# 259 bf16 products that nobody reads on TensorE, in 61 places where it waits, and other PSUM banks for the transposed weights

## The chip, the cores and the metric

One core of a Trainium2 chip. The metric is the device time of one execution in microseconds (us), the median over several runs. TensorE (PE) has a clock with two levels, 1.2 and 2.4 GHz; the profile lists the clock granted in each stretch as a share of full speed. VectorE is DVE, ScalarE is ACT, GpSimd is POOL, SyncE is SP.

## The reference

x and ctx are 128 x 64 x 128 floats: 8192 tokens of 128 channels. Two layers follow each other, each an attention and a channel mix, every one added to its input:

```python
# layer 0, attention (mLSTM, 4 heads of 32, sequences of 64)
log_D = where(causal, cs[s] - cs[t], -inf) + igate[t]
D = exp(log_D - max(log_D, axis=-1))
C = (q @ k.T / sqrt(32)) * D
h = (C / (max(|sum(C)|, exp(-max_log_D)) + 1e-6)) @ v     # then a layernorm per head
# layer 0, ffn: the input is quantised, y = (x_q @ weight_fp8.T) * scales + bias
# layer 1, attention over a window around a learned position p = S * sigmoid(v_p . tanh(W_p q))
a = softmax(q @ W_a.T @ c.T) * exp(-(s - p)**2 / (2 * sigma**2))
# layer 1, channel mix
r = sigmoid((mu_r * x + (1 - mu_r) * x_prev) @ W_r.T)
k = square(relu((mu_k * x + (1 - mu_k) * x_prev) @ W_k.T))
out = r * (k @ W_v.T)
```

## The kernel before, in words

The tokens are cut into 16 groups of 4 tiles of 128 tokens. A group passes four stages: A, the mLSTM attention; B, the quantised ffn; C, the window attention; D, the channel mix. Each engine has its own program, a loop over steps that is written out by hand: `step(i)` calls the parts in a fixed order, each for another group, so that the stages of some ten groups overlap (`works(i, 9)` with `key(i - 9)` means that the key of group i - 9 is made in step i). Nothing is reordered at run time: what stands behind a waiting instruction on its engine waits too. Semaphores join the engines.

The head of stage A, its "front" (`ctx_transposes`, `q_transposes`, `gate_products`, `gates_transpose`, `key_weights`), runs by the table FRONT for two groups in each of the steps 0 to 3, for one in steps 4 to 11, and for none later. The gates of a group go from PSUM through ACT to a DMA on SP's queue (`gate_rows`, line 357), then through a chain on DVE for one to four groups at once (CHAIN_GROUPS), then by another DMA on SP's queue (`group_parts`, line 366) to PE's `decay_1` and `decay_0`, whose results ACT exponentiates; DVE multiplies the scores with them (`weights`), and `heads_0` and `heads_1` (line 1539) multiply these with v.

PE's results go into eight PSUM banks of 128 x 512 floats. `read_out[b]` holds what has to be waited for before bank b is written again, and `wait_read_out(b)` waits for it. In stage D one bank, 7, serves `x4_transposes` (line 1637), `key` (1644), `value` (1663) and `receptance` (1653, 1654), one after the other: transposes, then ACT's copies and DVE's `x_k`, then the key, then ACT's `k_relu` and POOL's `k_act`, then the value and the receptance, and DVE's `w_raw` (`d_gate`, line 1336), which reads the bank last. Before the first step `transpose_weights` puts six transposed weight matrices into banks 2 to 7, and ACT's `copy_weights` and DVE read them from there.

Of the kernel before, what the change touches and what calls it, by code (L numbers as in the profile page):

```python
# [40 lines left out]
def xattn_ffn_two_layers(  # L41
# [16 lines left out]
    CHAIN_GROUPS = [[0], [1, 2], [3, 4, 5], [6, 7, 8, 9], [10, 11, 12, 13], [14, 15]]  # L58
    CHAIN_OF = [c for c, groups in enumerate(CHAIN_GROUPS) for _ in groups]
# [8 lines left out]
    with ExitStack() as stack:  # L68
# [36 lines left out]
        WA, WP, WR, WK, WV, WF = range(NW)  # L105
        w_raw = sb("w_raw", [P, NW, D])
# [223 lines left out]
        def _(sp):  # L330
# [43 lines left out]
            def step(i):  # L374
                if works(i, 36):
                    spread_parts(i - 36)
                if works(i, 89):
                    store(i - 89)
# [4 lines left out]
                for g in fronts(i, 35):  # L383
                    spread_gates(g)

            for i in range(105):
                step(i)
# [3 lines left out]
        def _(pool):  # L391
# [206 lines left out]
            def step(i):  # L598
                if i == 2:
                    make_causal()  # L600
                if works(i, 9):
                    c_weigh(i - 9)
                if works(i, 4):
                    h_scale(i - 4)
                if works(i, 8):
                    c_dist(i - 8)
                if works(i, 3):
                    v_center(i - 3)
                if works(i, 5):
                    b_clamp(i - 5)  # L610
                if works(i, 13):
                    d_add(i - 13)
                if works(i, 12):
                    d_square(i - 12)
                if works(i, 5):
                    b_magic(i - 5)
                if works(i, 4):
                    a_add(i - 4)
                if works(i, 5):
                    b_shifted(i - 5)  # L620
                for g in fronts(i, 0):
                    a_rstd(g)
                if works(i, 10):
                    d_rstd(i - 10)
                if works(i, 4):
                    b_rstd(i - 4)
                if works(i, 6):
                    c_rstd(i - 6)

            make_row_masks()  # L630
            make_picks()
            make_ramps()
# [4 lines left out]
        def _(act):  # L637
# [16 lines left out]
            def copy_weights():  # L654

                for n in (WA, WP, WK, WV):
                    act.wait_ge(w_transposed, n + 1)
                    rows = HID if n == WP else D
                    act.activation(w_t[:, n, 0:rows], bank[2 + n][:, 0:rows], ACT.Copy, scale=0.5 if n == WV else 1.0)\
# [224 lines left out]
            def step(i):  # L884
                if works(i, 4):
                    b_norm(i - 4)
                if works(i, 6):
                    c_norm(i - 6)
                if works(i, 11):
                    r_tanh_copy(i - 11)  # L890
                for c in chains(i, 2):
                    chain_floor(c)
                if works(i, 5):
                    x_q_copy(i - 5)
                if works(i, 2):
                    decay_exp_1(i - 2)
                if works(i, 2):
                    decay_exp_0(i - 2)
                if works(i, 8):
                    att_copy(i - 8)  # L900
                if works(i, 4):
                    b_abs(i - 4)
# [4 lines left out]
                for g in fronts(i, 0):  # L907
                    a_norm(g)
                if works(i, 6):
                    c_copy(i - 6)  # L910
                if works(i, 7):
                    c_gauss(i - 7)
                if works(i, 2):
# [11 lines left out]
                for g in fronts(i, 0):  # L925
                    ctx_copy(g)
                for g in fronts(i, 0):
# [7 lines left out]
                if works(i, 6):  # L935
                    z_tanh(i - 6)

            load_weights()
            spread_constants()
            copy_weights()  # L940
            for i in range(27):
# [3 lines left out]
        def _(dve):  # L945
# [20 lines left out]
            def prepare_weights():  # L966
# [6 lines left out]
                for n, share in enumerate((mu, one_less_mu)):  # L973
                    then(dve.tensor_scalar(w_mix[:, n, :], bank[2 + WR][:, 0:D], share[:, 0:1], None, ALU.mult))

                then(dve.tensor_scalar(w_rest[:, 0, :], bank[2 + WF][:, 0:D], w_scale[:, 0:1], in_scale[:, 0:1],
# [362 lines left out]
            def step(i):  # L1339
                for c in chains(i, 3):  # L1340
                    chain_max(c)
                if works(i, 4):
                    h_apply(i - 4)
                for c in chains(i, 3):
                    chain_split(c)
                if works(i, 10):
                    c_add(i - 10)
# [12 lines left out]
                if i == 1:  # L1360
                    prepare_weights()
                if works(i, 11):
                    d_mix(i - 11)
                if works(i, 6):
                    c_stats(i - 6)
                for g in fronts(i, 2):
                    v_mean_copy(g)
                if works(i, 8):
                    c_max(i - 8)
                if works(i, 4):  # L1370
                    b_stats(i - 4)
                if works(i, 3):
                    h_norm(i - 3)
                if works(i, 5):
                    b_round(i - 5)
                if works(i, 3):
                    h_spread(i - 3)
                for g in fronts(i, 0):
                    a_shift(g)
                for c in chains(i, 2):  # L1380
                    chain_abs(c)
                if works(i, 10):
                    d_shift(i - 10)
                if works(i, 3):
                    h_newton_1(i - 3)
                for c in chains(i, 2):
                    chain_z(c)
                if works(i, 4):
                    b_shift(i - 4)
# [354 lines left out]
```

## Time and profile before

| | |
|---|---|
| time, median of 3 runs | 472.18 us (471.92 to 472.47) |
| the profiled execution | 472.74 us, of which 471.0 us are the span of its trace |
| PE busy | 376.0 us, 80% |
| DVE, ACT, POOL busy | 299.3, 288.1, 243.6 us |

Busy shares are means over a start that waits for the first loads, a middle in which the stages overlap, and an end in which only stage D is left. The releaser behind an idle time is the event that came last before the instruction started. The time of a matmul tells at which level of the clock it ran when the same operation is seen in two lengths.

### The profile page before, as it was taken

The numbers are of one execution on the slowest core, as the hardware profiler recorded it, in microseconds if no ns is written. First come the engines' busy times: TensorE is split into PE (matmuls) and PEld (weight loads), VectorE is DVE, ScalarE is ACT, GpSimd is POOL, SyncE is SP. The second block draws the span as 40 slices with busy tenths as digits, with TensorE's granted clock in tenths as the row PEclk, the third lists the DMA queues.
The fourth block names the chain that finished last, engine by engine and source line by source line (L and its number), as shares of the span: only waits on it lengthen the run. The fifth ranks groups of instructions, "written<-read, shape, count | busy, mean of one in ns | idle before, by whom it ended". The sixth has DMA issues, their size and how long they took to land.

```text
span 471.0 us, 13054 instructions
## 1 busy us (share of the span) xinstructions
PE 376.0 (80%) x4435; PEld 276.8 (59%) x4454; DVE 299.3 (64%) x1311; ACT 288.1 (61%) x707; POOL 243.6 (52%) x354
## 2 busy tenths in 40 slices
PE   1354686777897889999899979999998799877664
PEld 1222454454465566777678666877786577655444
DVE  1835346373456795688999699898879766553200
ACT  2632331442437546789859866888988889864320
POOL 5630103214255274677555847789887975443202
PEclk9999999999959756899969997999999989978755
DMA  5991000000000000000000002000000000000001
GB/s 148 294 287 28 9 2 8 8 2 9 3 8 9 3 8 2 8 10 8 5 8 4 19 2 57 3 26 25 24 3 24 24 24 24 24 24 22 23 24 45
DMA packets 31780, 15.13 MB, mean 32 GB/s; under 512 B 4731, under 2 KB 31714, under 8 KB 31714
## 3 DMA queue, kind: packets, MB, share of 16 engines
q1 hardware_dynamic: 30048, 13.85, 11.0%
q8 instruction: 36, 0.59, 0.5%
q10 hardware_dynamic: 1666, 0.45, 0.5%
q14 instruction: 30, 0.25, 0.2%
HBM read 8.85 MB, written 4.19 MB: 28 GB/s over the span
## 4 chain that ended last, share of the span: by engine, by line
issue 42%; POOL 30%; PE 13%; SPq 8%; DVE 3%; ACT 3%; POOLq 1%; DMA 0%; ACTq 0%; DVEq 0%
POOL clipped L565 4%; POOL rstd_b L485 3%; SPq L347 3%; POOL rstd_c L504 3%; SPq L346 3%; POOL v_aug L524 3%; POOL k_act L589 2%; POOL rstd_d L516 2%; POOL magic L558 2%; POOL clipped L550 2%; PE banks L1466 2%; POOL dist L573 2%; POOL pg L582 2%; POOL x_all L595 1%; PE banks L1653 1%
## 5 line engine op out<-in xcount | busy, mean ns | idle before, releaser
L536 POOL TENSOR_TENSOR h_s<-h_n,head_scale 128x512 f32<-128x512 f32 x16 | 20.3, 1269 | 44.7 <-DVE h_n L1183 44.7
L1117 DVE SCALAR_TENSOR_TENSOR weights<-banks,decay 128x512 f32<-128x512 f32 x16 | 11.0, 690 | 45.8 <-issue 29.2
L582 POOL TENSOR_TENSOR pg<-prob,gauss 128x256 f32<-128x256 f32 x16 | 11.6, 727 | 50.6 <-DVE prob L1283 50.6
L595 POOL TENSOR_TENSOR x_all<-x_all,w_raw 128x512 f32<-128x512 f32 x16 | 20.4, 1272 | 30.6 <-DVE w_raw L1336 30.6
L1487 PE MATMUL banks<-q_t,ctx_t 32*64 32x64 f32 x1024 | 34.0, 250 | 2.4 <-issue 2.4
L1653 PE MATMUL banks<-w_mix,x_now 128*128 128x128 f32 x128 | 31.0, 330 | 4.9 <-DVE w_raw L1336 4.9
L1487 PEld LDWEIGHTS banks<-q_t,ctx_t 32*64 32x64 f32 x1024 | 31.7, 156 | 5.3 <-issue 4.5
L739 ACT ACTIVATE decay<-banks 128x512 f32<-128x512 f32 x16 | 9.6, 598 | 34.8 <-PE banks L1516 34.8
L854 ACT ACTIVATE normed_d<-x_all,shift_d,rstd_d 128x128 f32<-128x128 f32 x64 | 26.3, 483 | 7.5 <-DVE shift_d L1321 7.5
L1466 PE MATMUL banks<-ctx_t,w_t 128*128 128x512 f32 x32 | 28.3, 980 | 2.7 <-ACT kw_all L709 2.7
L1644 PE MATMUL banks<-x_k,w_t 128*128 128x512 f32 x32 | 19.2, 683 | 12.8 <-DVE x_k L1327 12.8
L1654 PE MATMUL banks<-w_mix,x_prev 128*128 128x128 f32 x128 | 29.0, 315 | 0.0
L1663 PEld LDWEIGHTS banks<-w_t,k_act 128*128 128x128 f32 x128 | 19.5, 234 | 15.4 <-ACT k_relu L873 14.5
L1433 PEld LDWEIGHTS banks<-ident,ctx_all 128*128 128x128 f32 x64 | 11.7, 201 | 28.0 <-ACT ctx_t L685 17.7
L1653 PEld LDWEIGHTS banks<-w_mix,x_now 128*128 128x128 f32 x128 | 23.5, 229 | 7.3 <-DVE w_raw L1336 5.8
L1433 PE MATMUL banks<-ident,ctx_all 128*128 128x128 f32 x64 | 14.8, 376 | 16.1 <-ACT ctx_t L685 16.1
L1336 DVE SCALAR_TENSOR_TENSOR w_raw<-r_tanh,banks 128x512 f32<-128x512 f32 x16 | 11.0, 689 | 26.3 <-PE banks L1663 26.3
L1514 PE MATMUL banks<-row_cols,group_parts 96*64 96x512 bf16 x64 | 16.4, 511 | 12.6 <-DVE h_n L1183 5.2
L677 ACT ACTIVATE normed_a<-x_all,shift_a,rstd_a 128x128 f32<-128x128 f32 x64 | 25.8, 483 | 1.1 <-DVE shift_a L1010 1.1
L786 ACT ACTIVATE normed_c<-x_all,shift_c,rstd_c 128x128 f32<-128x128 f32 x64 | 26.2, 486 | 0.0
L880 ACT ACTIVATE r_tanh<-banks 128x512 f32<-128x512 f32 x16 | 9.4, 590 | 27.5 <-PE banks L1654 27.5
L763 ACT ACTIVATE normed_b<-x_all,shift_b,scale_b 128x128 f32<-128x128 f32 x64 | 26.2, 486 | 0.0
(213 smaller groups left out, 1171.3 us busy)
## 6 DMA issues: line engine op xcount, KB each, us to landing
x_all<-in_x_dram SPq DMA_DIRECT2D x16, 256.0 KB, 5.4
ctx_all<-in_ctx_dram SPq DMA_DIRECT2D x16, 256.0 KB, 5.4
out_dram<-x_all SPq DMA_DIRECT2D x16, 256.0 KB, 2.3
gate_rows<-gate_cols SPq DMA_DIRECT2D x128, 2.0 KB
group_parts<-parts SPq DMA_DIRECT2D x48, 20.0 KB, 1.8
w_raw<-in_L_ffn_weight_fp_dram ACTq DMA_DIRECT2D x1, 64.0 KB
w_raw<-in_L_xattn_W_a_dram ACTq DMA_DIRECT2D x1, 64.0 KB
w_raw<-in_L_ffn_W_r_dram ACTq DMA_DIRECT2D x1, 64.0 KB
```

Of the source, the lines that this page charges most:

```text
L536: pool.tensor_tensor(h_s[:, :, :], h_n[:, :, :].rearrange("p (j h) d -> p j (h d)", h=NH), head_scale[:, :].unsqueeze(1).to_broadcast([P, ...
L582: pool.tensor_tensor(pg[:, :, :], prob[:, :, :], gauss[:, :, :], ALU.mult).then_inc(pg_ready, 1)
L595: pool.tensor_tensor(x_all[:, g, :, :], x_all[:, g, :, :], y.rearrange("p (j d) -> p j d", j=TPG), ALU.add)\
L677: act.activation(normed_a[g % 2][:, j, :], x_all[:, g, j, :], ACT.Identity, bias=shift_a[g % 2][:, j:j + 1], scale=rstd_a[g % 2][:, j:j + ...
L763: act.activation(normed[B_][:, j, :], x_all[:, g, j, :], ACT.Identity, bias=shift[B_][:, j:j + 1], scale=scale_b[:, j:j + 1]).then_inc(nor ...
L786: act.activation(normed[C_][:, j, :], x_all[:, g, j, :], ACT.Identity, bias=shift[C_][:, j:j + 1], scale=rstd[C_][:, j:j + 1]).then_inc(no ...
L854: act.activation(normed[D_][:, j, :], x_all[:, g, j, :], ACT.Identity, bias=shift[D_][:, j:j + 1], scale=rstd[D_][:, j:j + 1]).then_inc(no ...
L1433: last = pe.transpose(bank_ctx[:, P * j:P * j + P], ctx_all[:, g, j, :], ident[:, :])
L1466: pe.matmul(bank_q[:, :], w_t[:, WA, :], ctx_t[g % RING][:, :], start=True, stop=True).then_inc(kw_in_psum, 1)
L1487: last = pe.matmul(score_ps[h % 2][half, h // 2, j, :], ctx_t[g % RING][head, tokens], q_t[g % RING][head, tokens], start=True, stop=True)
L1653: pe.matmul(bank[7][:, tokens], x_now[:, tokens], w_mix[:, 0, :], start=True, stop=False)
L1654: last = pe.matmul(bank[7][:, tokens], x_prev[:, 2 * j:2 * j + 2, :], w_mix[:, 1, :], start=False, stop=True)
```

## The change: what it does

A table, SPARE, gives for a part of PE's program and a group a bank and a number. Ahead of that part PE waits until the bank has been read out, and then issues that number of bf16 matmuls of 128 x 512, the identity by the identity, into it. Nobody reads their results, and `start=True` in the next real product overwrites them. There are 61 such places with 259 products. Bank 7 is free for them until stage D begins, bank 1 once the fronts have ended; so the transposed weights go into banks 0 and 2 to 6, and the first `q_transposes` (bank 0) waits for the copy of one of them. ACT copies the weights inside step 0, behind `ctx_copy`.

The steps of all engines are cut anew, with other numbers behind the names of the parts. On PE the order stays the same but for the products added and one `value`. On DVE `d_gate` is put ahead of `shift_c`, `chain_z` and `shift_b`, and some small operations of the stages A to C change places; on ACT `b_abs`, `c_copy`, `c_gauss`, `c_norm` and `chain_floor` do; on POOL `d_square`, `v_center` and `c_rstd`. SP's order is the same.

```diff
+    SPARE = {
+        "att_transposes": {11: (1, 2)},
+        "ctx_transposes": {1: (7, 15), 3: (7, 6), 5: (7, 4), 7: (7, 7)},
+        "decay_1": {0: (7, 14), 1: (7, 18), 5: (7, 6), 11: (6, 3)},
+        "gate_products": {1: (7, 2), 3: (7, 2), 5: (7, 2), 7: (7, 2), 8: (7, 3), 9: (7, 3), 10: (7, 1), 14: (4, 4)},
+        "gates_transpose": {0: (7, 2), 1: (7, 2), 2: (7, 3), 3: (7, 2), 4: (7, 3), 5: (7, 2), 6: (7, 4), 7: (7, 2), 10: (7, 4)},
+        "heads": {3: (7, 1)},
+        "key": {8: (1, 3), 9: (1, 3), 10: (1, 2), 11: (1, 6), 12: (1, 8), 13: (1, 10), 14: (1, 10), 15: (1, 10)},
+        "key_weights": {1: (7, 7), 3: (7, 3), 5: (7, 3), 7: (7, 3)},
+        "q_transposes": {1: (7, 7), 3: (7, 3), 5: (7, 3), 7: (7, 3)},
+        "receptance": {14: (1, 3), 15: (1, 3)},
+        "scores": {0: (7, 2), 1: (7, 2), 2: (7, 2)},
+        "transpose_weights": {0: (1, 15)},
+        "value": {11: (1, 3), 12: (1, 3), 13: (1, 3), 14: (1, 3), 15: (1, 3)},
+        "x4_transposes": {8: (1, 4), 9: (1, 4), 14: (1, 3), 15: (1, 3)},
+    }
...
+        W_BANK = (0, 2, 3, 4, 5, 6)
...
-                    pe.transpose(bank[2 + n][:, 0:rows], w_raw[0:rows, n, :], ident[0:rows, 0:rows])\
+                    pe.transpose(bank[W_BANK[n]][:, 0:rows], w_raw[0:rows, n, :], ident[0:rows, 0:rows])\
                         .then_inc(w_transposed, 1)
...
+            def spare_products(block, g):
+
+                if g in SPARE[block]:
+                    b, count = SPARE[block][g]
+                    wait_read_out(b)
+                    for _ in range(count):
+                        pe.matmul(bank[b], ident_bf[:, :], ident_bf[:, :].unsqueeze(1).to_broadcast([P, TPG, P]), start=True, stop=True)
+
...
+                if works(i, 2):
+                    spare_products("decay_1", i - 2)
+                    decay_1(i - 2)
...
+                for g in fronts(i, 1):
+                    spare_products("key_weights", g)
+                    key_weights(g)
+                if works(i, 10):
+                    spare_products("key", i - 10)
+                    key(i - 10)
```

PE's program around the first group's heads, before: the transposes of the gates, the heads, the key weights (line 1466) of two groups, and the next front.

```order
L1473 MATMUL banks<-ident,gate_cols 128x128 x2
L1535 MATMUL banks<-back,exp_row 64x16 x2
L1539 MATMUL banks<-v_aug,weights 64x33 x16
L1548 MATMUL banks<-v_aug,weights 64x33 x16
L1466 MATMUL banks<-ctx_t,w_t 128x512 x2
L1433 MATMUL banks<-ident,ctx_all 128x128 x8
```

The same place now; L1693 is the line of the added products.

```order
L1693 MATMUL banks<-ident_bf 128x512 x3
L1491 MATMUL banks<-ident,gate_cols 128x128
L1693 MATMUL banks<-ident_bf 128x512 x2
L1491 MATMUL banks<-ident,gate_cols 128x128
L1553 MATMUL banks<-back,exp_row 64x16 x2
L1557 MATMUL banks<-v_aug,weights 64x33 x16
L1566 MATMUL banks<-v_aug,weights 64x33 x16
L1484 MATMUL banks<-ctx_t,w_t 128x512
L1693 MATMUL banks<-ident_bf 128x512 x3
L1484 MATMUL banks<-ctx_t,w_t 128x512
L1451 MATMUL banks<-ident,ctx_all 128x128 x4
L1693 MATMUL banks<-ident_bf 128x512 x4
```

Between the parts of the two groups of a step stand 2 to 4 added products each; the order of the rest is the old one.

PE's last group in stage D, before.

```order
L1637 MATMUL banks<-ident,normed_d 128x128 x4
L1644 MATMUL banks<-x_k,w_t 128x512
L1663 MATMUL banks<-w_t,k_act 128x128 x4
L1653 MATMUL banks<-w_mix,x_now 128x128
L1654 MATMUL banks<-w_mix,x_prev 128x128
```

And now.

```order
L1693 MATMUL banks<-ident_bf 128x512 x3
L1655 MATMUL banks<-ident,normed_d 128x128 x4
L1693 MATMUL banks<-ident_bf 128x512 x10
L1662 MATMUL banks<-x_k,w_t 128x512
L1693 MATMUL banks<-ident_bf 128x512 x3
L1681 MATMUL banks<-w_t,k_act 128x128 x4
L1693 MATMUL banks<-ident_bf 128x512 x3
L1671 MATMUL banks<-w_mix,x_now 128x128
L1672 MATMUL banks<-w_mix,x_prev 128x128
```

Each of the four waits of this ring has products in front of what waits, ten of them ahead of the key.

DVE's program around `w_raw` (`d_gate`) of one step late in the middle, before.

```order
L1163 SCALAR_TENSOR_TENSOR h_near<-h_bend,h_seed 128x16
L1205 SCALAR_TENSOR_TENSOR shift_b<-mv_b,scale_b 128x4
L1336 SCALAR_TENSOR_TENSOR w_raw<-r_tanh,banks 128x512
L1255 SCALAR_TENSOR_TENSOR pos_gt<-pos_r,pos 128x4
L1260 SCALAR_TENSOR_TENSOR pos_fl<-pos_r,pos_gt 128x4
```

And now.

```order
L1181 SCALAR_TENSOR_TENSOR h_near<-h_bend,h_seed 128x16
L1354 SCALAR_TENSOR_TENSOR w_raw<-r_tanh,banks 128x512
L1258 SCALAR_TENSOR_TENSOR shift_c<-mv_c,rstd_c 128x4
L1273 SCALAR_TENSOR_TENSOR pos_gt<-pos_r,pos 128x4
L1278 SCALAR_TENSOR_TENSOR pos_fl<-pos_r,pos_gt 128x4
L1284 TENSOR_SCALAR edge<-pos_fl 128x4
L1285 TENSOR_SCALAR edge<-pos_fl 128x4
L1186 TENSOR_TENSOR h_square<-h_near 128x16
L1188 SCALAR_TENSOR_TENSOR h_slope<-h_square,h_var 128x16
L1193 SCALAR_TENSOR_TENSOR h_rstd<-h_slope,h_near 128x16
L1223 SCALAR_TENSOR_TENSOR shift_b<-mv_b,scale_b 128x4
```

`shift_b` stood directly ahead of `w_raw` and now stands nine instructions behind it.

## Rows read from the trace of the kernel before

**Rows 1.** The page's head: span and busy time of each engine.

```profile
span 471.0 us, 13054 instructions
PE 376.0 (80%) x4435; PEld 276.8 (59%) x4454; DVE 299.3 (64%) x1311; ACT 288.1 (61%) x707; POOL 243.6 (52%) x354
```

**Rows 2.** Windows: stretch, length, busy us (instructions) by engine, PEclk, DMA share, GB/s.

```profile
60.00:110.00 50.00, 37.23 (x350) 23.24 (x350) 27.93 (x104) 16.11 (x38) 9.10 (x11) 1.00 0.02 4
170.00:180.00 10.00, 8.68 (x91) 6.42 (x88) 7.61 (x35) 4.61 (x11) 6.50 (x10) 0.50 0.04 9
454.00:468.00 14.00, 10.00 (x34) 7.54 (x34) 1.40 (x3) 1.19 (x2) 3.22 (x3) 0.50 0.07 20
```

**Rows 3.** PE's timeline, heads of groups 0 to 7: start, us, engine, line, idle before.

```profile
58.04 1.92 PE L1539 MATMUL banks<-v_aug,weights 64*64 64x33 f32 x32
...
87.82 1.92 PE L1539 MATMUL banks<-v_aug,weights 64*64 64x33 f32 x32
...
114.69 1.92 PE L1539 MATMUL banks<-v_aug,weights 64*64 64x33 f32 x32
...
135.19 1.92 PE L1539 MATMUL banks<-v_aug,weights 64*64 64x33 f32 x32
...
151.19 1.70 PE L1539 MATMUL banks<-v_aug,weights 64*64 64x33 f32 x32
...
173.58 1.92 PE L1539 MATMUL banks<-v_aug,weights 64*64 64x33 f32 x32
...
194.08 1.12 PE L1539 MATMUL banks<-v_aug,weights 64*64 64x33 f32 x32
...
208.83 1.12 PE L1539 MATMUL banks<-v_aug,weights 64*64 64x33 f32 x32
```

**Rows 4.** PE's timeline, one bf16 product of 512 columns and its successor, twice.

```profile
131.69 0.63 PE L1569 MATMUL banks<-bias_parts,ones_bf 128*128 128x512 bf16 x1
132.12 1.49 PE L1572 MATMUL banks<-w_parts,x_q_t 128*128 128x128 bf16 x12
...
147.55 0.38 PE L1569 MATMUL banks<-bias_parts,ones_bf 128*128 128x512 bf16 x1
147.77 0.83 PE L1572 MATMUL banks<-w_parts,x_q_t 128*128 128x128 bf16 x12
```

**Rows 5.** PE's timeline, decay products and key weights.

```profile
51.29 0.64 PE L1514 MATMUL banks<-row_cols,group_parts 96*64 96x512 bf16 x2 [0.47 <-issue]
...
64.34 2.07 PE L1466 MATMUL banks<-ctx_t,w_t 128*128 128x512 f32 x2 [0.68 <-ACT kw_all L709]
...
81.08 0.64 PE L1514 MATMUL banks<-row_cols,group_parts 96*64 96x512 bf16 x2 [3.38 <-DMA group_parts<-parts]
...
226.05 1.12 PE L1466 MATMUL banks<-ctx_t,w_t 128*128 128x512 f32 x2
```

**Rows 6.** SP's timeline in the second step.

```profile
77.40 1.82 SPq L366 DMA_DIRECT2D group_parts<-parts  x3
79.33 10.88 SPq L357 DMA_DIRECT2D gate_rows<-gate_cols  x16
```

**Rows 7.** DVE's timeline around one w_raw.

```profile
375.85 0.17 DVE L1205 SCALAR_TENSOR_TENSOR shift_b<-mv_b,scale_b 128x4 f32<-128x4 f32 x1 [1.38 <-POOL scale_b L491]
375.96 0.69 DVE L1336 SCALAR_TENSOR_TENSOR w_raw<-r_tanh,banks 128x512 f32<-128x512 f32 x1
```

**Rows 8.** PE's timeline, the receptance behind that w_raw and what follows it.

```profile
376.70 0.77 PE L1653 MATMUL banks<-w_mix,x_now 128*128 128x128 f32 x2 [1.82 <-DVE w_raw L1336]
...
380.32 0.68 PE L1618 MATMUL banks<-ident,pg 64*64 64x64 f32 x16
```

**Rows 9.** PE's timeline, three of the last keys and the last value.

```profile
406.24 1.13 PE L1644 MATMUL banks<-x_k,w_t 128*128 128x512 f32 x2 [1.31 <-DVE x_k L1327]
...
416.93 1.32 PE L1644 MATMUL banks<-x_k,w_t 128*128 128x512 f32 x2 [1.90 <-DVE x_k L1327]
...
454.08 2.08 PE L1644 MATMUL banks<-x_k,w_t 128*128 128x512 f32 x2 [2.51 <-DVE x_k L1327]
456.84 2.08 PE L1663 MATMUL banks<-w_t,k_act 128*128 128x128 f32 x8 [0.69 <-ACT k_relu L873]
```

More of the change, by code:

```diff
@@ L382, in step @@
                     load(g)
-                for g in fronts(i, 35):
-                    spread_gates(g)
-            for i in range(105):
+            for i in range(84):
                 step(i)
@@ L658, in copy_weights @@
                     rows = HID if n == WP else D
-                    act.activation(w_t[:, n, 0:rows], bank[2 + n][:, 0:rows], ACT.Copy, scale=0.5 if n == WV else 1.0)\
+                    act.activation(w_t[:, n, 0:rows], bank[W_BANK[n]][:, 0:rows], ACT.Copy, scale=0.5 if n == WV else 1.0)\
                         .then_inc(w_copied, 1)
@@ L912, in step @@
                     c_gauss(i - 7)
+                for g in fronts(i, 0):
+                    a_norm(g)
                 if works(i, 2):
@@ L926, in step @@
                     ctx_copy(g)
+                if i == 0:
+                    copy_weights()
                 for g in fronts(i, 0):
@@ L936, in step @@
                     z_tanh(i - 6)
+                if works(i, 5):
+                    c_norm(i - 5)
+                if works(i, 3):
+                    b_norm(i - 3)
+                if works(i, 10):
+                    r_tanh_copy(i - 10)
+                if works(i, 4):
+                    x_q_copy(i - 4)
+                if works(i, 1):
+                    decay_exp_1(i - 1)
+                for c in chains(i, 1):
+                    chain_floor(c)
             load_weights()
             spread_constants()
-            copy_weights()
-            for i in range(27):
+            for i in range(26):
                 step(i)
@@ L1339, in step @@
             def step(i):
+                if works(i, 5):
+                    b_stats(i - 5)
+                if i == 2:
+                    prepare_weights()
+                if works(i, 4):
+                    h_norm(i - 4)
+                if works(i, 6):
+                    b_round(i - 6)
+                if works(i, 4):
+                    h_spread(i - 4)
+                for c in chains(i, 3):
+                    chain_abs(c)
+                if works(i, 11):
+                    d_shift(i - 11)
+                if works(i, 4):
+                    h_newton_1(i - 4)
+                if works(i, 13):
+                    d_gate(i - 13)
+                if works(i, 7):
+                    c_shift(i - 7)
+                if works(i, 9):
+                    c_edges(i - 9)
+                for c in chains(i, 3):
+                    chain_z(c)
+                if works(i, 4):
+                    h_newton_2(i - 4)
+                for c in chains(i, 3):
+                    chain_log(c)
+                if works(i, 5):
+                    b_shift(i - 5)
+                if works(i, 9):
+                    c_ends(i - 9)
+                for g in fronts(i, 1):
+                    a_shift(g)
                 for c in chains(i, 3):
@@ L1670, in step @@
                 if works(i, 6):
                     hidden(i - 6)
-                for g in fronts(i, 0):
-                    ctx_transposes(g)
                 if works(i, 11):
+                    spare_products("value", i - 11)
                     value(i - 11)
                 for g in fronts(i, 0):
+                    spare_products("ctx_transposes", g)
+                    ctx_transposes(g)
+                for g in fronts(i, 0):
+                    spare_products("q_transposes", g)
@@ L1705, in step @@
-                if works(i, 5):
-                    c_transposes(i - 5)
-                if works(i, 1):
-                    heads_0(i - 1)
-                    heads_1(i - 1)
-                for g in fronts(i, 0):
-                    key_weights(g)
-                if works(i, 9):
-                    key(i - 9)
+            spare_products("transpose_weights", 0)
             transpose_weights()
```

185 lines of the change are left out of this document (75 added, 110 removed).

## The prediction

> **What bounds the kernel now.** I read the page's head first, then PE's timeline, then the windows of the stretches in which PE is slow. The head shows PE as the busiest engine, 376.0 us of 471.0, and so 95.0 us in which it waits [rows 1]. That share alone would make TensorE's work the bound, but it hides two kinds of step. In PE's timeline the same operation has two lengths. The heads take 1.92 us for groups 0 to 3 and 5, and 1.12 for 6 and 7 [rows 3]; two key weights 2.07 against 1.12 [rows 5]; a bf16 product of 512 columns reaches its successor after 0.43 (131.69 to 132.12) or 0.22 us (147.55 to 147.77) [rows 4]. The long forms are those of 1.2 GHz, the short ones those of 2.4. The listed clock doesn't always say so: the window from 60 to 110 is listed with 1.00, while the heads and key weights in it have the long durations [rows 2, 3, 5]; I go by durations there.
>
> Before the slow stretches PE had been waiting: from 60 to 110 it is busy for 37.23 of 50 us, and no other engine for more than 27.93 [rows 2]. There a step is one serial circle: heads, key weights, gates, SP's DMAs, the chain, decay, weights, heads. PE's part of it lies on the path at the lower level, and PE waits 3.38 us for `group_parts` [rows 5]. The distance from heads to heads is 29.78 and 26.87 us for the first two steps, then 20.50, 16.00, 22.39, 20.50 and 14.75 [rows 3]. The last is a step with one front, like those before it, but at the higher level.
>
> At the end stage D of the last groups is a ring through bank 7. Its cycle, key to key, was 10.69 us at the higher level (406.24 to 416.93); the last three cycles took 37.15 together (416.93 to 454.08), and the keys in them grow from 1.13 to 2.08 us [rows 9]. From 454 to 468 PE is busy 10.00 of 14 us at a listed 0.50 [rows 2].
>
> **The change part by part.** *The products themselves.* No row shows the identity times the identity; the nearest are the two of [rows 4], so one costs 0.22 or 0.43 us, and all 259 cost 57 or 111 us of PE's 95.0 idle ones. Where they fit into the wait that stands there they cost nothing; what is over delays all that follows on PE. I take 0.22. Four places decide. Ahead of `decay_1` of group 0 stand 14, 3.1 us, and the wait there was 0.47 [rows 5]: they overrun by 2.6. The 18 of group 1 take 4.0 against 3.38 [rows 5]: 0.6 over. Ten before a key take 2.2, and the wait is 2.51 where nothing else stands before the key [rows 9]; at 0.43 they would be 1.8 over. Three before a value take 0.66 of 0.69 [rows 9]; the three before a receptance I have no row for, and bound them between 0 and 0.66. Against the 2.6 and 0.6 stands that PE's work ahead of the first heads also runs at the higher level, at some 0.54 to 0.58 of its length (1.12 of 2.07 or 1.92). How much PE work stands there I have no row for; I set the two equal and let the heads of group 0 begin where they did, bounds 2 us earlier and 3 later.
>
> *The clock in the first steps.* If TensorE is kept busy it holds its higher level, as it does from the heads at 194.08 on. A step of two groups then loses on its path the key weights of two groups, 0.95 each (2.07 - 1.12), 1.9; eight bf16 decay products of 0.21 (0.43 - 0.22), 1.7; and the two heads of 0.80 (1.92 - 1.12), 1.6: 5.2 us. Two such steps: -10.4. The second has another limit close by: SP issues `group_parts` at 77.40 and 16 `gate_rows` from 79.33 to 90.21, without a gap [rows 6]. What PE gains before them starts them earlier, but their 10.88 us stay. Bounds for the two steps together: -6 to -14.
>
> *The steps with one front, up to group 6.* 20.50 (group 2 to 3) becomes 14.75, as 194.08 to 208.83: -5.75. 16.00 becomes 14.75: -1.25. The step of 22.39 holds a chain; in its window from 170 to 180 PE is busy 8.68 of 10 us at 0.50, DVE 7.61 [rows 2]. With PE at half its length DVE is the next, so I take 10 - 7.61 = -2.4, bounds 0 and -4.3. 20.50 (group 5 to 6) becomes 14.75: -5.75. Together -15.15. For the later steps I take nothing, since their heads have the short form already and the two later chains load DVE as this one does.
>
> *`w_raw` before `shift_b`.* DVE waited 1.38 us for POOL's `scale_b`, with `w_raw` queued behind `shift_b` [rows 7]; PE's receptance waited 1.82 us for `w_raw`, and then ran until 380.32 at the lower level: 16 products in 3.6 us [rows 8]. The wait goes, -1.4, and the products halve, -1.8: -3.2. What is late next is the tanh behind the receptance, off PE; `shift_b` now comes some nine small operations later, 0.17 us each if they are like itself [rows 7], and its reader has the rest of the step. Without that cover the 1.4 come back. The other moves on DVE, ACT and POOL I cost at nothing, since no step of the middle has them as its last wait but the chain's; bounds -2 and +4.
>
> *The weights in other banks.* `transpose_weights` and the 15 products ahead of it fall into the start, where PE waits for x and ctx; the first `q_transposes` now waits for ACT's copy of a weight. Cost 0, bound +2 at the worst.
>
> *The end.* Three cycles of 10.69 in place of 37.15: 32.07, so -5.1. Behind the last key PE is busy 10.00 us at the lower level [rows 2]; at the higher half of it goes: -5.0.
>
> *The sum.* -10.4 - 15.15 - 3.2 - 5.1 - 5.0 = -38.85 us. In some of the stretches the clock will still fall: the single-front steps 8 to 10 have only 2 to 4 added products ahead of one or two parts, and the keys of groups 8 to 10 three. I keep back 4 us for them (two thirds of one slow step's 5.75; bounds 0 and 12). That leaves -34.85: 472.74 of the profiled execution become 437.9, and as this lay 0.56 above the median of 472.18, 437.5 to 438; I say 438.
>
> The Trainium skill, "TensorE: Matmul & The Clock Gate", Part 1 (the section on the warm-up mystery), speaks against so much: for a model, it says, the ramp costs less than 1% of a typical kernel's span. That would be an estimate of at most 4.7 us and about 467.5. The trace disagrees here: two steps of one kind differ by 5.75 us alone (20.50 and 14.75), and there are several of them.
>
> **The rivals.** *A*, the forecast: 438, its own range 428 (nothing kept back, the second step at its lower bound) to 448 (12 kept back, the first steps at -8).
>
> *B: the clock rises and falls again.* The products fill the two-group steps and the end, but the steps with one front have few, and PE still waits in them on the chain's DMAs. Then the -15.15 don't come, less the 4 kept back: 438 + 11.15 = 449. For it: the table has 1 to 4 products at a place there. Against: without any the clock was up from 194 on in steps where PE is nearly always busy.
>
> *C: PE's time is not what ends last.* DVE, ACT and POOL take the place of PE in every step, and only what follows the last key comes, 5.0: 467.7. For it: the circle of the first steps goes through SP, ACT, POOL and DVE too, and SP's 10.88 us stand in it. Against: 14.75 and 20.50 for the same work, with the same other engines. The rule of the skill would end at the same place by another way.
>
> *D: slower.* The clock stays at its lower level in spite of the products, since they stand in groups with other waits between them. Then each costs 0.43, all of them 111 us, and the waits are 95.0 in all: at least 16.4 us have no cover, 472.74 + 16.4, some 489. It decides from the point where PE still waits at the lower level behind them, first at the 14 and 18 before `decay_1`: 6.0 and 7.7 us against waits of 0.47 and 3.38. For it: from 60 to 110 PE was busy three quarters of the time and was nevertheless slow. Against: from 194 on it holds the higher level, and the products leave less waiting than the middle has.
>
> **How the numbers follow.** A 0.62, B 0.21, C 0.09, D 0.08. The time is A's, 438. The range goes from 424, below A's 428 by the bounds of the moved operations and of the chain step, to 460, so that B with its bounds is in it and C and D, 0.17, are out. A measurement of this kernel tells about 0.2%, 0.9 us, from no change. A, B and most of C are faster by more: 0.90; 0.02 for a C in which the end doesn't gain either; slower is D, 0.08.
>
> **What would show it.** Heads of 1.12 us from group 0 or 1 on, key weights of 1.12 and added products 0.22 apart; heads to heads near 24.6 and 21.7, then 14.75, 14.75, 20, 14.75; `decay_1` of group 1 without an idle time before it; `w_raw` no longer behind `scale_b`, and its receptance in half the time; keys 10.7 apart at the end, and about 12 us from the last key to the end of the span in place of 17. The forecast is wrong if the heads of groups 1 to 5 keep 1.92 us (B or D), if the steps keep their length with short heads (C), or if the added products show ends that push the parts behind them (D).

## The result, and the profile after

The changed kernel takes 450.81 us (median of 4 runs, 450.18 to 454.65) against 472.25: a ratio of 0.956, 95% interval 0.951 to 0.962. The forecast was 438 with a range of 424 to 460: the sign and the mechanism are right, the time lies in the range, and the gain is 21.4 us where 34 were forecast. On the chips of the experiments below the kernel before took between 464 and 478 us, and the ratios leave out executions more than 1.5% above a kernel's fastest; so besides the times, compared on one chip, distances between heads or keys are read. The table SPARE has 58 places, not 61 as the title says; the 259 products are right.

From the page of the kernel after; the last line is the group of the added products (busy us, mean ns of one, idle before).

```profile
span 449.6 us, 13570 instructions
...
PE 393.6 (88%) x4694; PEld 271.6 (60%) x4713; DVE 303.5 (68%) x1311; ACT 287.8 (64%) x707; POOL 247.0 (55%) x354
...
L1693 PE MATMUL banks<-ident_bf 128*128 128x512 bf16 x259 | 72.0, 409 | 2.4 <-POOL ident_bf L429 2.4
```

PE's busy time rose by 17.6 us over [rows 1] although the products are busy for 72.0: the rest of PE's work became 54 us shorter. Busy time is no measure of progress here. The heads answer to [rows 3]; they are those of groups 0 to 6, 8, 11 and 15.

```profile
58.01 1.12 PE L1557 MATMUL banks<-v_aug,weights 64*64 64x33 f32 x32
...
84.26 1.92 PE L1557 MATMUL banks<-v_aug,weights 64*64 64x33 f32 x32
...
105.83 1.12 PE L1557 MATMUL banks<-v_aug,weights 64*64 64x33 f32 x32
...
122.33 1.12 PE L1557 MATMUL banks<-v_aug,weights 64*64 64x33 f32 x32
...
137.03 1.26 PE L1557 MATMUL banks<-v_aug,weights 64*64 64x33 f32 x32
...
159.88 1.92 PE L1557 MATMUL banks<-v_aug,weights 64*64 64x33 f32 x32
...
180.42 1.12 PE L1557 MATMUL banks<-v_aug,weights 64*64 64x33 f32 x32
...
210.41 1.12 PE L1557 MATMUL banks<-v_aug,weights 64*64 64x33 f32 x32
...
281.93 1.12 PE L1557 MATMUL banks<-v_aug,weights 64*64 64x33 f32 x32
...
346.04 1.12 PE L1557 MATMUL banks<-v_aug,weights 64*64 64x33 f32 x32
```

Heads 8, 10 and 11 of the kernel before, which [rows 3] does not show:

```profile
224.06 1.12 PE L1539 MATMUL banks<-v_aug,weights 64*64 64x33 f32 x32
...
266.16 1.12 PE L1539 MATMUL banks<-v_aug,weights 64*64 64x33 f32 x32
...
289.65 1.12 PE L1539 MATMUL banks<-v_aug,weights 64*64 64x33 f32 x32
```

Heads 0 start where they did. Up to heads 2 the lead is 8.9 us (114.69 - 105.83), up to heads 6 13.7 (194.08 - 180.42). At heads 8 it is still 13.7, at heads 11 it is 7.7, at heads 15 7.9 (353.92 before): 6 us were given back between heads 8 and 11, 3.9 of them from heads 9 to 10 (22.24 us in place of 18.34). The rest is won behind heads 15. Not all heads are short: those of groups 1, 5 and 9 still take 1.92 us. Which ones are long changes between executions of one kernel: in after_again, the same kernel on another chip, the heads of group 1 take 1.12 us and those of groups 2, 3, 5 and 9 1.92. The last keys (groups 12, 13 and 15) answer to [rows 9]:

```profile
407.84 1.13 PE L1662 MATMUL banks<-x_k,w_t 128*128 128x512 f32 x2
...
417.67 1.12 PE L1662 MATMUL banks<-x_k,w_t 128*128 128x512 f32 x2 [0.35 <-DVE x_k L1345]
...
437.16 1.12 PE L1662 MATMUL banks<-x_k,w_t 128*128 128x512 f32 x2 [0.36 <-DVE x_k L1345]
```

All have the short form, the wait of 2.51 us before the last one is down to 0.36, and three cycles take 29.3 us in place of 37.2. From the last key to the end of the span are 12.4 us in place of 16.9.

Where the gain stopped is seen in PE's timeline at two chain steps, steps in which DVE runs the chain of several groups (heads 4 to 5 and 8 to 9):

```profile
153.65 1.04 PE L1693 MATMUL banks<-ident_bf 128*128 128x512 bf16 x4
...
158.29 0.47 PE L1491 MATMUL banks<-ident,gate_cols 128*128 128x128 f32 x1 [3.61 <-DVE weights L1126]
...
233.87 0.48 PE L1491 MATMUL banks<-ident,gate_cols 128*128 128x128 f32 x1 [4.05 <-DVE weights L1126]
...
235.46 1.92 PE L1557 MATMUL banks<-v_aug,weights 64*64 64x33 f32 x32
...
257.70 1.12 PE L1557 MATMUL banks<-v_aug,weights 64*64 64x33 f32 x32
```

Four products stand in the first wait, none in the second; PE stands idle for 3.61 and 4.05 us until DVE has made the weights, and the heads behind both have the 1.92 us of 1.2 GHz. The windows of these two steps and the two that follow them (stretch, length, busy us by engine, PEclk):

```profile
137.00:159.90 22.90, 18.94 (x232) 12.87 (x229) 19.53 (x75) 12.05 (x30) 11.34 (x15) 0.82 0.03 7
159.90:180.40 20.50, 19.79 (x233) 14.23 (x232) 11.44 (x57) 13.33 (x35) 11.09 (x15) 0.62 0.02 5
210.40:235.50 25.10, 19.34 (x279) 14.33 (x276) 23.93 (x91) 18.51 (x48) 16.13 (x22) 0.96 0.03 7
235.50:257.70 22.20, 22.05 (x279) 16.73 (x278) 13.23 (x62) 16.44 (x42) 11.71 (x15) 0.82 0.03 7
```

In the third DVE is busy for 23.93 of 25.10 us and bounds it (the first is alike, less plainly), in the second and fourth PE is busy nearly throughout: the wait comes where PE is not the bound, and the low clock behind it where it is. In the kernel before, the fall came earlier in the second of these chain steps, and PE's timeline there shows the opposite case (the last lines are the transpose of the gates and the heads of group 9):

```profile
232.38 0.43 PE L1454 MATMUL banks<-q_t,gate_w_q 128*32 128x128 f32 x8 [1.52 <-ACT q_t L692]
...
239.26 0.63 PE L1654 MATMUL banks<-w_mix,x_prev 128*128 128x128 f32 x2
...
246.91 0.33 PE L1473 MATMUL banks<-ident,gate_cols 128*128 128x128 f32 x1
...
247.82 1.12 PE L1539 MATMUL banks<-v_aug,weights 64*64 64x33 f32 x32
```

After the wait of 1.52 us PE ran slowly through most of DVE's chain (a pair of receptance products takes 0.63 us there; the kernel after has 0.39), came to the transpose without a wait, and had its clock back for the heads. Slow work in a step that another engine bounds was free: from heads 8 to 9 are 23.76 us here, and 24.38 in fill_heads below, where PE is fast throughout.

### The profile page after: what moved, and what is told of

It reads as the page before. It is cut to its first block, busy times and chain, and to the rows that moved or that the text cites. A ratio compares the mean times of both kernels' runs of the same rounds, so it can differ in the third digit from the quotient of the medians.

```text
span 449.6 us, 13570 instructions
## 1 busy us (share of the span) xinstructions
PE 393.6 (88%) x4694; PEld 271.6 (60%) x4713; DVE 303.5 (68%) x1311; ACT 287.8 (64%) x707; POOL 247.0 (55%) x354
## 4 chain that ended last, share of the span: by engine, by line
PE 28%; issue 28%; POOL 22%; DVE 8%; SPq 8%; ACT 4%; POOLq 1%; DMA 0%; ACTq 0%; DVEq 0%
PE banks L1693 4%; PE banks L1484 3%; SPq L364 3%; POOL x_all L560 3%; POOL h_s L553 3%; SPq L363 3%; POOL clipped L582 2%; POOL rstd_b L502 2%; PE banks L1566 2%; POOL k_act L606 2%; PE banks L1557 2%; POOL magic L575 2%; POOL v_aug L541 2%; PE banks L1662 2%; PE banks L1681 2%
## 5 line engine op out<-in xcount | busy, mean ns | idle before, releaser
L1693 PE MATMUL banks<-ident_bf 128*128 128x512 bf16 x259 | 72.0, 409 | 2.4 <-POOL ident_bf L429 2.4
L1693 PEld LDWEIGHTS banks<-ident_bf 128*128 128x128 bf16 x259 | 26.1, 106 | 32.1 <-issue 14.2
L553 POOL TENSOR_TENSOR h_s<-h_n,head_scale 128x512 f32<-128x512 f32 x16 | 20.4, 1273 | 23.6 <-DVE h_n L1201 23.6
L1505 PE MATMUL banks<-q_t,ctx_t 32*64 32x64 f32 x1024 | 29.2, 224 | 0.8 <-issue 0.8
L1505 PEld LDWEIGHTS banks<-q_t,ctx_t 32*64 32x64 f32 x1024 | 27.2, 133 | 3.7 <-issue 2.8
L1671 PE MATMUL banks<-w_mix,x_now 128*128 128x128 f32 x128 | 26.3, 287 | 1.9 <-DVE w_raw L1354 1.7
L490 POOL TENSOR_TENSOR rstd_a<-var_eps_a,half_power 128x4 f32<-128x4 f32 x16 | 16.6, 1039 | 20.8 <-ACT normed_a L694 19.9
L606 POOL TENSOR_TENSOR k_act<-k_relu 128x512 f32<-128x512 f32 x16 | 16.7, 1041 | 16.6 <-PE banks L1681 16.6
L1672 PE MATMUL banks<-w_mix,x_prev 128*128 128x128 f32 x128 | 24.7, 275 | 0.0
L612 POOL TENSOR_TENSOR x_all<-x_all,w_raw 128x512 f32<-128x512 f32 x16 | 20.4, 1272 | 3.7 <-DVE w_raw L1354 3.1
L1681 PEld LDWEIGHTS banks<-w_t,k_act 128*128 128x128 f32 x128 | 15.6, 192 | 10.6 <-ACT k_relu L890 9.9
L1671 PEld LDWEIGHTS banks<-w_mix,x_now 128*128 128x128 f32 x128 | 19.3, 191 | 4.4 <-DVE w_raw L1354 3.6
```

What stands on the lines that cost most here:

```text
L553: pool.tensor_tensor(h_s[:, :, :], h_n[:, :, :].rearrange("p (j h) d -> p j (h d)", h=NH), head_scale[:, :].unsqueeze(1).to_broadcast([P, ...
L606: pool.tensor_tensor(k_act[:, :], k_relu[:, :], k_relu[:, :], ALU.mult).then_inc(k_act_ready, 1)
L1505: last = pe.matmul(score_ps[h % 2][half, h // 2, j, :], ctx_t[g % RING][head, tokens], q_t[g % RING][head, tokens], start=True, stop=True)
L1671: pe.matmul(bank[7][:, tokens], x_now[:, tokens], w_mix[:, 0, :], start=True, stop=False)
L1672: last = pe.matmul(bank[7][:, tokens], x_prev[:, 2 * j:2 * j + 2, :], w_mix[:, 1, :], start=False, stop=True)
L1681: last = pe.matmul(bank[7][:, P * j:P * j + P], k_act[:, P * j:P * j + P], w_t[:, WV, :], start=True, stop=True)
```

## The experiments

Theory P (of the products; W where it is about single waits): what counts is that TensorE works through its waits; every wait left open lowers the clock for what follows. Rivals: the new order makes the gain (O), the first steps or the chain steps are bound elsewhere (V), gains are given back by nature (G).

**The new order alone** (order_only).

```diff
-    SPARE = { ...58 entries... }
+    SPARE = { every part: {} }
```

> The changed kernel without any added product: only the new order on DVE, ACT and POOL and the other banks for the weights. Theory P (the products bring the time, the order next to nothing): 469 to 472 us; heads as in the kernel before (1.92 us up to group 3, heads of group 1 near 87.8), keys at the end more than 11 us apart; heads 9 to heads 10 about 18.3 us as before. Rival O (the order brings half of it, and it is also what lengthens the chain steps): 460 to 464 us, the last key cycles 9.8 us without any product, heads 9 to heads 10 near 22 us.

474.47 us, ratio 1.014 (1.005 to 1.023): the order alone gains nothing. Its first heads are the long ones, and so are the key weights behind them (2.07 us):

```profile
57.55 1.92 PE L1557 MATMUL banks<-v_aug,weights 64*64 64x33 f32 x32
```

One number of theory P's expectation failed: heads 9 to 10 took 21.74 us, not 18.3. Without a single product PE waits 3.64 us ahead of the same transpose here. From heads 6 to 15 are 165.2 us (166.9 in gate_only below, also without products), as 165.6 in the changed kernel and 159.8 in the kernel before. So the products don't lengthen this stretch; it points to a profiled execution of before that was a lucky one there, but no second trace of that kernel shows it.

**The products in the old order** (old_order): the table, the bank numbers and the calls put into the kernel before, nothing else.

> The kernel before with the 259 products in the same places and the weights in the other banks, every engine in its old order. Theory P: 451 to 455 us (one or two us for w_raw behind shift_b are not won); heads 9 to heads 10 near 22 us, since PE waits in the chain step and the clock falls. Rival O: 460 us or more, heads 9 to heads 10 at 18.3.

450.46 us, ratio 0.963 (0.955 to 0.971). The products alone bring it, and heads 9 to 10 are 21.50 us here too, with the old order of DVE: the new order is not what lengthens that step.

**Only the products of the end, only those before** (end_only, start_only).

```diff
     # end_only: all entries but these five removed; start_only: these five removed
         "att_transposes", "x4_transposes", "key", "value", "receptance"
```

> The changed kernel with only the products of stage D (key, value, receptance, x4_transposes and att_transposes). Theory P: the end brings 13.5 us by itself, the start nothing: 458 to 460 us; heads of group 6 near 194 as before, heads 9 to heads 10 at 18.3 since PE comes to the chain step late and at its lower clock and doesn't wait there. Rival G (whatever is won early is won at the end too, no part is given back): 465.

> The changed kernel without the products of stage D and of att_transposes; those of the first eleven steps stay. Theory P (start and end add up: without any 474.5, end alone 461.2, all 450.8): 464 us; last keys 11 to 13 us apart. Rival G (the start's gain is given back in the chain steps, the end makes all of it): 472 or more.

461.23 us, ratio 0.987 (0.978 to 0.996), and 464.38, 0.987 (0.980 to 0.993). On either chip the products of the end are worth the same: 474.47 - 461.23 = 13.2 where they are alone, and 464.38 - 451.39 = 13.0 where the others are there too (the whole change on that chip is below). The two parts add up, within a scatter of some us in each of these times. Of end_only's expectation heads 9 to 10 failed again (21.46). The keys of groups 13 and 15, of end_only and then of start_only:

```profile
430.45 1.13 PE L1662 MATMUL banks<-x_k,w_t 128*128 128x512 f32 x2 [0.35 <-DVE x_k L1345]
...
449.94 1.12 PE L1662 MATMUL banks<-x_k,w_t 128*128 128x512 f32 x2 [0.35 <-DVE x_k L1345]
```

```profile
422.72 1.26 PE L1662 MATMUL banks<-x_k,w_t 128*128 128x512 f32 x2 [2.51 <-DVE x_k L1345]
...
447.60 2.08 PE L1662 MATMUL banks<-x_k,w_t 128*128 128x512 f32 x2 [2.51 <-DVE x_k L1345]
```

Two cycles take 19.5 us with products and 24.9 without, in one and the same order of the other instructions.

**The same places, thin products** (thin).

```diff
-  pe.matmul(bank[b], ident_bf[:, :], ident_bf[:, :].unsqueeze(1).to_broadcast([P, TPG, P]), start=True, stop=True)
+  pe.matmul(bank[b][:, 0:16], ident_bf[:, :], ident_bf[:, 0:16], start=True, stop=True)
```

> The changed kernel with all 259 products in their places, but of 16 columns in place of 512. Theory P (what counts is that TensorE works through the wait): the products are too short to fill it, 468 to 476 us as without any, heads of 1.92 us in the first steps. Rival S (it is the waits for read-out banks or the finer order around the products, not their work): 450 us as with 512 columns.

472.22 us, ratio 1.005 (1.001 to 1.008). All 58 waits for read-out banks and all 259 instructions are there, and the gain is gone, with long heads and key weights (2.07 us):

```profile
58.50 1.92 PE L1557 MATMUL banks<-v_aug,weights 64*64 64x33 f32 x32
```

**The two waits of the chain steps filled** (fill_both).

```diff
-        "gates_transpose": {..., 10: (7, 4)},
+        "gates_transpose": {..., 10: (7, 20), 14: (3, 17)},
```

> The changed kernel with 33 more products in the two waits for weights in the chain steps of groups 5 and 9: 20 in place of 4 ahead of the transpose of the gates of group 10, and 17 into bank 3 ahead of that of group 14. Theory W (PE waits 3.6 and 4.1 us there, the clock falls and the following step, in which PE is the bound, runs at the lower level): heads 5 to 6 from 20.5 to about 14.8, heads 9 to 10 from 22.2 to about 18.3, together -9.7: 441 us. Rival V (DVE bounds these steps and the next ones too): no gain, 450 to 452, heads 5 to 6 at 20.5 with short durations. Should the 20 products be too many, heads 5 comes later than 159.9.

444.43 us, ratio 0.946 (0.934 to 0.958). PE's timeline at the first of the two places, and the heads behind both (groups 5, 6, 9 and 10):

```profile
156.84 4.49 PE L1693 MATMUL banks<-ident_bf 128*128 128x512 bf16 x20
...
162.64 1.12 PE L1557 MATMUL banks<-v_aug,weights 64*64 64x33 f32 x32
...
176.65 1.12 PE L1557 MATMUL banks<-v_aug,weights 64*64 64x33 f32 x32
...
231.06 1.12 PE L1557 MATMUL banks<-v_aug,weights 64*64 64x33 f32 x32
...
249.54 1.12 PE L1557 MATMUL banks<-v_aug,weights 64*64 64x33 f32 x32
```

Heads 5 to 6 took 14.01 us in place of 20.54, heads 9 to 10 18.48 in place of 22.24. The waits ahead of the transposes are down from 3.61 and 4.05 us to 0.39 and 0.28. That is 10.3 us as theory W says; the total is less since the first steps of this execution were slower (heads 4 at 141.5 in place of 137.0) and heads 11 to 12 took 17.66 us in place of 16.07.

**The waits for weights in the first steps filled too** (fill_all), beside the changed kernel on the same chip (after_again).

```diff
-        "gates_transpose": {..., 2: (7, 3), ..., 4: (7, 3), ..., 6: (7, 4), ..., 10: (7, 4)},
+        "gates_transpose": {..., 2: (7, 11), ..., 4: (7, 9), ..., 6: (7, 12), ..., 8: (7, 6), 9: (7, 6), 10: (7, 18), 14: (3, 17)},
-        "decay_1": {..., 11: (6, 3)},
+        "decay_1": {..., 11: (6, 14)},
```

> The changed kernel as it is, on the same chip as the next three, to compare with. 450 to 452 us if its executions are like those seen; both theories.

> The changed kernel with more products in the waits for weights ahead of the transposes of the gates, in the first six steps too (11, 9, 12, 6 and 6 for groups 2, 4, 6, 8 and 9; 18 and 17 for groups 10 and 14; 14 ahead of decay_1 of group 11). Theory W (each wait of 1.6 to 4 us there lets the clock fall for what follows): the key weights behind the heads of groups 0 to 4 go from 2.07 to 1.12 us, 1 to 2 us a step; with the two chain steps 436 to 440 us. Rival V (these steps are bound by SP, ACT and DVE; only the chain steps gain): 443 to 446 as with the two waits alone.

451.39 us for the change again, ratio 0.960 (0.953 to 0.966), and 436.96 with the waits filled, 0.928 (0.923 to 0.933). One place fell short: heads 11 to 12 grew from 16.07 to 19.68 us. The two waits of the step before them, of after_again:

```profile
275.52 0.39 PE L1530 MATMUL banks<-causal,ident_bf 128*128 128x512 bf16 x1 [2.77 <-DVE h_n L1201]
...
284.36 0.29 PE L1553 MATMUL banks<-back,exp_row 32*64 32x16 f32 x4 [2.13 <-issue]
```

And the second of them in fill_all:

```profile
263.37 0.40 PE L1553 MATMUL banks<-back,exp_row 32*64 32x16 f32 x4 [3.62 <-issue]
```

The 14 products ahead of `decay_1` close the first wait (0.40 us are left) and lengthen the one ahead of the heads, and the heads behind it take 1.92 us. In after_again both waits stand open and the heads and the key behind them are short: not every wait lowers the clock, and theory W says too much there. Nor does the length of the wait alone decide it. In fill_both the same two waits, 3.09 and 2.17 us, are followed by a key of 1.88 us; in the profiled execution of the changed kernel 3.09 and 2.12 us are not.

**That wait filled as well** (fill_heads).

```diff
-        "heads": {3: (7, 1)},
+        "heads": {3: (7, 1), 11: (3, 14)},
```

> The kernel with the waits filled in all steps, and 14 more products into bank 3 ahead of the heads of group 11, where it waited 3.6 us (its heads took 1.92 us, and heads 11 to 12 took 19.7 us). Theory W: heads 11 to 12 becomes 16.1, 433 us. Rival V (DVE bounds heads 11 to 12 as well): 437 as without them.

431.41 us, ratio 0.918 (0.914 to 0.923): the fastest kernel of this study, 4.3% below the change (0.918 over 0.960). Heads 11 to 12 are back at 16.08 us, no better than in the change itself. The first heads and key weights, heads 2 and 6, the 14 products and heads 12:

```profile
57.37 1.12 PE L1557 MATMUL banks<-v_aug,weights 64*64 64x33 f32 x32
...
59.35 1.13 PE L1484 MATMUL banks<-ctx_t,w_t 128*128 128x512 f32 x2
...
101.08 1.12 PE L1557 MATMUL banks<-v_aug,weights 64*64 64x33 f32 x32
...
164.64 1.12 PE L1557 MATMUL banks<-v_aug,weights 64*64 64x33 f32 x32
...
257.72 3.19 PE L1693 MATMUL banks<-ident_bf 128*128 128x512 bf16 x14
...
277.79 1.12 PE L1557 MATMUL banks<-v_aug,weights 64*64 64x33 f32 x32
```

In the changed kernel the same place of the first step reads

```profile
56.93 0.33 PE L1491 MATMUL banks<-ident,gate_cols 128*128 128x128 f32 x1 [2.04 <-DVE weights L1126]
...
60.48 2.07 PE L1484 MATMUL banks<-ctx_t,w_t 128*128 128x512 f32 x2
```

A wait of 2.04 us, and the first key weights behind the heads are long; with the wait filled they are short.

**Too many** (overfull).

```diff
-        "decay_1": {0: (7, 14), 1: (7, 18), ...},
+        "decay_1": {0: (7, 34), 1: (7, 38), ...},
```

> The same with 20 more products ahead of each of the decay_1 of groups 0 and 1 (34 and 38), where 0 and 1.7 us of wait are left. The price of a product that finds no wait: 0.22 us each, 20 of them 4.3 us for group 0 and 4.3 - 1.7 = 2.6 for group 1, 6.9 us more than without them, 440 if those come to 433. Rival H (they are hidden, PE is not on the path there): no difference.

438.44 us, ratio 0.933 (0.928 to 0.939), 7.0 us more than without the 40. The price is seen at group 0: 34 products in 7.51 us, and the first heads at 62.11 in place of 57.37, 4.7 us later for 20 products more.

```profile
49.07 7.51 PE L1693 MATMUL banks<-ident_bf 128*128 128x512 bf16 x34
...
62.11 1.06 PE L1557 MATMUL banks<-v_aug,weights 64*64 64x33 f32 x30
```

A product that finds no wait costs its 0.22 us (7.51 by 34) in full.

**`d_gate` alone, and the old order with the waits filled** (gate_only, old_fill_gate).

```diff
+                if works(i, 12):
+                    d_gate(i - 12)
                 for c in chains(i, 2):
                     chain_z(c)
                 if works(i, 4):
                     b_shift(i - 4)
-                if works(i, 12):
-                    d_gate(i - 12)
```

> The kernel before with only d_gate moved ahead of chain_z and shift_b, no product. The second and the third of the last ten keys stood 14.97 us apart; by the prediction's term -1.4 us for the wait alone, with PE's clock left as it is up to -3.2: 11.8 to 13.6 us there. The time of the whole near 469, which its scatter may hide. Rival: the wait of w_raw comes back behind another operation and the distance stays at 15.

> The old order of all engines with the same filled waits, and of the new order only d_gate ahead of chain_z and shift_b on DVE. If the rest of the new order brings nothing: the same time as the new order with them, 433, within 4 us. If the new order is worth something once the waits are filled: 438 or more.

`d_gate` alone: 470.83 us, ratio 1.000 (0.995 to 1.005). The receptance behind that `w_raw`, in PE's timeline:

```profile
382.19 0.49 PE L1653 MATMUL banks<-w_mix,x_now 128*128 128x128 f32 x2 [0.25 <-DVE w_raw L1336]
```

The trace is of an execution of 478.49 us, the longest of the ten. The wait of 1.82 us [rows 8] is down to 0.25, and without any product the clock didn't fall (the second pair of products took 0.39 us): both parts of the term came on PE. Yet the two keys stand 13.66 us apart in place of 14.97, 1.3 less and not 3.2, and the whole's time is hidden in the scatter. In order_only, with the same move and no product either, they stand 14.22 apart. In the old order with d_gate moved and all waits filled: 436.15, ratio 0.929 (0.922 to 0.935). That is within the 4 us of 433 that were to mean no difference, but 4.7 us above the 431.41 of the new order with the same products on the same chip: its fastest execution, 435.85, lies above the slowest there, 434.23. The difference stands in two chain steps (heads 8 to 9 27.73 against 24.38, heads 10 to 11 25.81 against 24.22). The first of them:

```profile
215.69 0.69 PE L1625 MATMUL banks<-kw_all,c_t 128*64 128x64 f32 x16 [2.53 <-DVE x_all L1317]
216.31 5.51 PE L1692 MATMUL banks<-ident_bf 128*128 128x512 bf16 x17
```

PE waits for DVE's `x_all` here, ahead of the 17 products and not behind them, and the transpose they stand in front of starts without a wait. The same wait stands in old_order (2.52 us), where `d_gate` is not moved, and not in the new order. So in these two steps the two orders have the wait in different places, and the table fits the new one.

## Why the forecast was right in kind and too large

The forecast's terms against the two profiles, and beside them the kernel with its waits filled (fill_heads, on another chip), also against the profile of before:

| stretch | forecast | measured | fill_heads |
|---|---|---|---|
| up to heads 0 | 0 | 0.0 | -0.7 |
| heads 0 to 2 | -10.4 | -8.8 | -12.9 |
| heads 2 to 6 | -15.15 | -4.8 | -15.8 |
| heads 6 to 15 | 0 | +5.8 | +1.3 |
| `w_raw`, keys 7 to 9 | -3.2 | -1.2 | -1.4 |
| last three key cycles | -5.1 | -7.8 | -7.8 |
| behind the last key | -5.0 | -4.5 | -4.5 |
| kept back | +4 | | |
| sum | -34.85 | -21.4 | -41.8 |

**Right.** Much of what was to show it, showed: short heads at group 0, products 0.22 us apart where the clock is up, 12.4 us behind the last key. thin and order_only exclude that the waits or the order do it; overfull confirms the price of a product. The start overran as little as taken: heads 0 are at 58.01 with 14 products in front of a wait of 0.47. In the two-group steps -3.5 and -5.3 came of 5.2 each; fill_heads shows what was missing, the waits ahead of the heads.

**What did not show.** The heads of groups 1 and 5 kept their 1.92 us, which the prediction had named as a sign of B or D, the first key weights behind heads 0 kept 2.07, and `decay_1` of group 1 still waits 1.99 us for `group_parts` (at 78.16).

**Mis-sized: the 4 us kept back.** They were to cover all stretches in which the clock still falls. Without them the sum was -38.85; with the waits filled the kernel gains 41.8, so what the prediction took for a step at the higher clock was about right. The table of the change left so many waits open that 20.4 us of this didn't come (41.8 - 21.4), more than the bound of 12. The time lies in the range partly because terms cancel: +5.8 where nothing was taken, and 2.7 us more at the three last cycles. (The lower end of A's own range, 428, doesn't follow from its two terms: without the 4 us and with -14 for the first steps it is 430.4.)

**Wrong: the steps with one front.** The step that failed is "With PE at half its length DVE is the next, so I take 10 - 7.61 = -2.4" and the -5.75 for the step behind it. I had read the bound of one window and let each step keep its own gain. In fact PE waited longer for DVE: 22.39 became 22.85 us, PE stood idle for 3.61, lost its clock, and the next step, where it is the bound, stayed at 20.54. That the gain was there is shown by fill_both: with 16 more products at that place the next step took 14.01. The chain step itself took 20.70 in fill_heads, where a wait of 1.66 us ahead of heads 4 is filled as well, so DVE did not bound all of its 22.85. Of the other two steps heads 2 to 3 gained 4.0 of the 5.75, heads 3 to 4 all of its 1.25.

**Wrong: "for the later steps I take nothing".** I argued that their heads were short already and the two later chains load DVE alike. The prediction says twice that the clock holds from 194 on; in the same trace it is granted at 0.55 from 232.4 to 243.0, in the DVE-bound step, which is why the time before was short. After, and in order_only, end_only, old_order, thin and gate_only as well, the clock was down at heads 9 (1.92 us), and heads 9 to 10 took 21.5 to 22.2 us. So of the 6 us given back a share that is not known, perhaps all, is the profiled execution of before, not the change.

**Rival B**, with a chance of 0.21, came nearest in price (449). Its mechanism, the clock that rises and falls again, is what happened, and 10.35 of its 15.15 us for the steps with one front didn't come; that its price fits to 2 us is luck, since the later steps and the end are not in it. The waits were mostly others: those ahead of heads 1, 5 and 9 end with DVE's `weights`, and of the chain's DMAs only the 1.99 us above is left; the two-group steps lost some as well. The Trainium skill, "TensorE: Matmul & The Clock Gate", section "HAM oscillation — how this bites in real kernels", tells of a kernel in which the work behind each wait for a DMA starts at the low clock, every time anew; the trace agrees at the two chain steps, though their waits end with DVE, with 20.54 against 14.01 us for one step. The prediction's 467.5 came from the sentence of the Trainium skill, in Part 1 of the same page, that the ramp costs under 1% of a typical span; that sentence is about the ramp at a kernel's start, and here the clock falls again and again: filling the waits took 8% off (ratio 0.918).

**The end** came out larger than forecast because the cycle is 9.83 us there, not the 10.69 that I took from an earlier pair of keys; the shorter one was not taken apart. The term of `w_raw` was mis-sized by the clock's share: the receptance ran in half the time, but from its start to the next key 8.2 us passed (367.34 to 375.56), as 8.0 before (376.70 to 384.66), so its end doesn't set that key. The 1.2 to 1.3 us that came are about the wait (1.4 were taken for it).

## What to carry to other kernels

Look at every wait of TensorE for what comes after it: a wait in a step that another engine bounds costs nothing itself, but the slow work behind it does as soon as TensorE is the bound again. Fill it up to the point where the waited-for event arrives (wait divided by 0.22 us for products of 512 columns), look for the wait that this leaves, lengthens or moves (2.13 to 3.62 us in fill_all), and fill that. What goes beyond is paid in full, and so are products that stand behind the wait because the order around them is another. Predict such a change step by step with the bound of each, don't let a step keep a gain that its neighbour's bound takes, and count the waits that stay open: they decided more here than the price of any step.

## What the runs showed of the hardware that was not expected

The same waits need not have the same end. 3.09 and 2.12 us around `decay_1` and heads 11 left the clock up in the changed kernel, behind 3.09 and 2.17 us it fell in fill_both, and behind 1.52 us in the kernel before. What else decides it is open.

The listed clock disagreed with the durations in one place only of those compared, from 60 to 110 us of the kernel before. In the changed kernel it is listed at 0.50 from 84.2 to 86.0, from 159.9 to 165.0 and from 235.5 to 242.0 us, where the heads take 1.92.
